# Bias rows of four residual operands: from additions on GpSimd to accumulating DMA transfers

### Which function is being tuned?

```python
x = x + L0(x)   # y = x + relu(x @ Wd + bd) @ Wu + bu;  (y - mean(y)) * rsqrt(var(y) + eps) * g + b
x = x + L1(x)   # additive pooling: masked softmax over one score per row
x = x + L2(x)   # attention, 16 heads, sparse or dense by sequence;  out @ Wo.T + bo
x = x + L3(x)   # y = x + relu(x @ W1 + b1) @ W2 + b2;  (y - mean(y)) * rsqrt(var(y) + eps) * g + b
```

### Which lines change?

`x_sb` and `y_sb` are no longer computed from one loaded copy of x: each is filled with its bias row, broadcast to all rows by a load of SyncE, and then a transfer issued by GpSimd adds x from HBM to it. `x3b` is filled with the last layer's bias row in the same way, and a transfer adds `x3` from SBUF. For `x3` the order is the other way: the spilled operand is loaded as before, and a transfer adds the broadcast row `bo_sb`. The waits of VectorE count the completions of these transfers, 16 each.

```diff
--- before.py
+++ after.py
@@ -192,7 +192,7 @@
         xin = sb("xin", [P, C, S])
         xT = sb("xT", [P, C, S])
         wd_sb, bd_sb, wu_sb = sb("wd_sb", [P, C, P]), sb("bd_sb", [P, 1]), sb("wu_sb", [P, D])
-        bu_sb, g0_sb, be0_sb = sb("bu_sb", [P, D]), sb("g0_sb", [P, D]), sb("be0_sb", [P, D])
+        g0_sb = sb("g0_sb", [P, D])
         z_sb = sb("z_sb", [P, S])
         y_sb = sb("y_sb", [P, T, D])
         stats, mv, rstd = sb("stats", [P, T, 6]), sb("mv", [P, T, 2]), sb("rstd", [P, T])
@@ -244,7 +244,7 @@
         x3b = sb("x3b", [P, T, D])
         idx_i, idx_f, idx_m = y3[:, 0, 0:NH].bitcast(I32), y3[:, 1, 0:NH], y3[:, 2, 0:NH]
         lw1_sb, lb1_sb, lw2_sb = sb("lw1_sb", [P, C, A3]), sb("lb1_sb", [A3, 1]), sb("lw2_sb", [A3 + 1, D])
-        lg_sb, lb_sb = sb("lg_sb", [P, D]), sb("lb_sb", [P, D])
+        lg_sb = sb("lg_sb", [P, D])
         newt, newt3 = sb("newt", [P, T]), sb("newt3", [P, T])
         h3 = sb("h3", [A3 + 1, S])
         stats3, mv3, rstd3 = sb("stats3", [P, T, 6]), sb("mv3", [P, T, 2]), sb("rstd3", [P, T])
@@ -266,7 +266,7 @@
         s_f_read = sem("s_f_read")
         s_z, s_zc, s_y, s_x1, s_x1T, s_x1Tc, s_h, s_hc = (sem(n) for n in (
             "s_z", "s_zc", "s_y", "s_x1", "s_x1T", "s_x1Tc", "s_h", "s_hc"))
-        s_xbu, s_typ, s_pinT = sem("s_xbu"), sem("s_typ"), sem("s_pinT")
+        s_xbu, s_xbe, s_typ, s_pinT = sem("s_xbu"), sem("s_xbe"), sem("s_typ"), sem("s_pinT")
         s_row, s_colf, s_colc, s_arg, s_exp1 = (sem(n) for n in ("s_row", "s_colf", "s_colc", "s_arg", "s_exp1"))
         s_pT, s_pTc, s_u, s_uc, s_pool, s_x2 = (sem(n) for n in ("s_pT", "s_pTc", "s_u", "s_uc", "s_pool", "s_x2"))
         s_x2T, s_x2Tc, s_qk, s_qkc, s_v, s_vc = (sem(n) for n in ("s_x2T", "s_x2Tc", "s_qk", "s_qkc", "s_v", "s_vc"))
@@ -324,7 +324,7 @@
 
 
 
-        LOADW, LOADP, LOADF = 3, 4, 6
+        LOADW, LOADP, LOADF = 3, 3, 6
         FIRST, LAST = 1, B - 1
 
 
@@ -353,10 +353,8 @@
                 for d_, s_ in ((wd_sb[:], at(wd, i).rearrange("(c p) k -> p c k", p=P)), (bd_sb[:], at(bd, i).unsqueeze(1)),
                                (wu_sb[:], at(wu, i))):
                     sp.dma_start(d_, s_).then_inc(s_loadw, 16)
-                if b > 0:
-                    sp.dma_start(x_sb[:], x[b].rearrange("(t p) d -> p t d", p=P)).then_inc(s_loadp, 16)
-                for d_, s_ in ((bu_sb[:], at(bu, i).unsqueeze(0).to_broadcast([P, D])),
-                               (be0_sb[:], at(ln0_b, i).unsqueeze(0).to_broadcast([P, D])),
+                for d_, s_ in ((y_sb[:], at(bu, i).unsqueeze(0).unsqueeze(0).to_broadcast([P, T, D])),
+                               (x_sb[:], at(ln0_b, i).unsqueeze(0).unsqueeze(0).to_broadcast([P, T, D])),
                                (g0_sb[:], at(ln0_g, i).unsqueeze(0).to_broadcast([P, D]))):
                     sp.dma_start(d_, s_).then_inc(s_loadp, 16)
 
@@ -366,8 +364,8 @@
                                   min_val=0, max_val=lw1.shape[0] - 1)
                 src = [at(lw1, i).rearrange("(c p) k -> p c k", p=P), at(lb1, i).unsqueeze(1), at(lw2, i),
                        at(lb2, i).unsqueeze(0), at(lg, i).unsqueeze(0).to_broadcast([P, D]),
-                       at(lb, i).unsqueeze(0).to_broadcast([P, D])]
-                dst = [lw1_sb[:], lb1_sb[:], lw2_sb[0:A3, :], lw2_sb[A3:A3 + 1, :], lg_sb[:], lb_sb[:]]
+                       at(lb, i).unsqueeze(0).unsqueeze(0).to_broadcast([P, T, D])]
+                dst = [lw1_sb[:], lb1_sb[:], lw2_sb[0:A3, :], lw2_sb[A3:A3 + 1, :], lg_sb[:], x3b[:]]
                 w = b
                 after(sp, s_out_sb, w)
                 for d_, s_ in zip(dst, src):
@@ -378,7 +376,7 @@
                 w = b * 16 + 16
                 sp.wait_ge(s_spill, w)
                 after(sp, s_y3in, 2 * b)
-                after(sp, s_x3lb, b)
+                after(sp, s_x3lb, 16 * b)
                 sp.dma_start(x3[:], at(x2_dram, b).rearrange("(t p) d -> p t d", p=P)).then_inc(s_unspill, 16)
 
             def spill(b):
@@ -961,7 +959,6 @@
                 act.wait_ge(s_unlisted, t + 1)
                 act.copy(count_sb[:, t, :], tally(t)[:]).then_inc(s_cnt_read, 1)
 
-            act.dma_start(x_sb[:], x[0].rearrange("(t p) d -> p t d", p=P)).then_inc(s_loadp, 16)
             for sem_, loads in ((s_early, EARLY), (s_pooling, POOLING)):
                 for d_, s_ in loads:
                     act.dma_start(d_, s_).then_inc(sem_, 16)
@@ -1098,7 +1095,7 @@
                 if t in (2, 2.5):
                     k = int(t > 2)
                     if k == 0:
-                        dve.wait_ge(s_xbu, 2 * b + 1)
+                        dve.wait_ge(s_xbu, (b + 1) * 16)
                     dve.wait_ge(s_y, 2 * b + k + 1)
                     y = y_sb[:, 2 * k:2 * k + 2, :].rearrange("p t d -> p (t d)")
                     link(dve.tensor_tensor(y, psP[1 - k][:], y, ALU.add))
@@ -1112,7 +1109,7 @@
                     apply1(y_sb, mv, g0_sb)
                 if t == 6:
                     after(dve, s_pool, 2 * b)
-                    dve.wait_ge(s_xbu, 2 * b + 2)
+                    dve.wait_ge(s_xbe, (b + 1) * 16)
                     apply2(x1, y_sb, rstd, x_sb, lambda ins: ins.then_inc(s_x1, 1))
                 if t == 10:
                     dve.wait_ge(s_typ, b + 1)
@@ -1163,7 +1160,7 @@
             def last_layer(b, t):
                 if t in (12.5, 15.5):
                     k = int(t > 12.5)
-                    dve.wait_ge(s_x3in, b + 1)
+                    dve.wait_ge(s_x3in, (b + 1) * 16)
                     dve.wait_ge(s_x3p, 2 * b + k + 1)
                     r = x3[:, 2 * k:2 * k + 2, :].rearrange("p t d -> p (t d)")
                     dve.tensor_tensor(r, psF[:], r, ALU.add).then_inc(s_x3, 1)
@@ -1184,7 +1181,7 @@
                     dve.wait_ge(s_rstd3, b + 1)
                     apply1(y3, mv3, lg_sb)
                 if t == 27:
-                    dve.wait_ge(s_x3lb, b + 1)
+                    dve.wait_ge(s_x3lb, (b + 1) * 16)
                     apply2(y3, y3, rstd3, x3b, lambda ins: ins.then_inc(s_out_sb, 1))
 
             def slots(b, new, old):
@@ -1339,10 +1336,8 @@
             def biased(b):
 
                 pool.wait_ge(s_loadp, (b + 1) * LOADP * 16)
-                pool.tensor_tensor(y_sb[:], x_sb[:], bc(bu_sb[:], T), ALU.add).then_inc(s_xbu, 1)
-                pool.wait_ge(s_xbu, 2 * b + 1)
-                pool.tensor_tensor(x_sb[:], x_sb[:], bc(be0_sb[:], T), ALU.add).then_inc(s_xbu, 1)
-                pool.wait_ge(s_xbu, 2 * b + 2)
+                pool.dma_start(y_sb[:], x[b].rearrange("(t p) d -> p t d", p=P), accum_op=ALU.add).then_inc(s_xbu, 16)
+                pool.dma_start(x_sb[:], x[b].rearrange("(t p) d -> p t d", p=P), accum_op=ALU.add).then_inc(s_xbe, 16)
 
             def types_for(b):
 
@@ -1390,7 +1385,7 @@
             def residual(b):
                 pool.wait_ge(s_bo, 1)
                 pool.wait_ge(s_unspill, (b + 1) * 16)
-                pool.tensor_tensor(x3[:], x3[:], bc(bo_sb[:], T), ALU.add).then_inc(s_x3in, 1)
+                pool.dma_start(x3[:], bc(bo_sb[:], T), accum_op=ALU.add).then_inc(s_x3in, 16)
 
             def inverse(m, r, new, made, done, n):
 
@@ -1412,7 +1407,7 @@
                 pool.wait_ge(s_x3, 2 * b + 2)
                 pool.wait_ge(s_loadf, (b + 1) * LOADF * 16)
                 after(pool, s_out_sb, b)
-                pool.tensor_tensor(x3b[:], x3[:], bc(lb_sb[:], T), ALU.add).then_inc(s_x3lb, 1)
+                pool.dma_start(x3b[:], x3[:], accum_op=ALU.add).then_inc(s_x3lb, 16)
 
             def iteration(b):
                 p1, p2, f1, f2 = b + 1 < B, b + 2 < B, 0 <= b - 1 < B, 0 <= b - 2 < B
```

### Where does the old version spend its time?

One profiled execution on the slowest core, in us unless ns is written; L12 is line 12 of the kernel. 1 busy time (PEld: TensorE's weight loads), 2 busy tenths in 40 slices (PEclk: granted clock), 3 DMA queues, 4 the chain that ended last, 5 costly groups with the idle time before them and its releaser, 6 DMA issues.

```text
span 924.3 us, 11733 instructions
## 1 busy us (share of the span) xinstructions
PE 692.5 (75%) x2950; PEld 332.5 (36%) x2950; DVE 712.4 (77%) x1903; ACT 319.6 (35%) x651; POOL 337.4 (37%) x495
## 2 busy tenths in 40 slices
PE   4489468788968778976686877789877968866763
PEld 2234234344534344443232332333443434323241
DVE  8788675998898999698866676965898677778642
ACT  1023124445434534243232333452423333423410
POOL 3324222724624852274230533422751051421121
PEclk9589869989989987697686798998987768877855
DMA  6105420643552363126401131311251124211010
GB/s 177 51 24 166 131 52 34 215 90 115 178 120 59 102 190 87 58 102 192 87 2 57 58 131 64 92 35 58 91 157 60 49 102 143 70 58 41 2 63 26
DMA packets 72951, 82.91 MB, mean 90 GB/s; under 512 B 12700, under 2 KB 64676, under 8 KB 72868
## 3 DMA queue, kind: packets, MB, share of 16 engines
q1 hardware_dynamic: 68260, 80.91, 29.3%
q10 hardware_dynamic: 4608, 1.08, 0.6%
HBM read 48.01 MB, written 33.55 MB: 88 GB/s over the span
## 4 chain that ended last, share of the span: by engine, by line
PE 47%; DVE 35%; issue 10%; ACT 4%; POOL 2%; ACTq 1%; DVEq 1%; DMA 0%; POOLq 0%
DVE psS L1034 6%; PE psS L613 5%; PE psP L592 5%; PE psO L649 5%; DVE prob L1047 4%; PE psT L623 4%; DVE y_sb L1090 4%; DVE y L1090 3%; PE psO L635 3%; DVE mx L1034 3%; PE psP L579 3%; DVE y L1094 2%; PE psP L578 2%; PE psF L709 2%; PE psP L513 2%
## 5 line engine op out<-in xcount | busy, mean ns | idle before, releaser
L1034 DVE CUSTOM_DVE_ANT_0 psS<-psS,unlisted 128x256 f32<-128x256 f32 x448 | 176.2, 455 | 54.5 <-PE psS L613 38.8
L613 PE MATMUL psS<-Ks,Qs 96*128 96x256 bf16 (+1 forms) x512 | 114.9, 326 | 127.6 <-DVE mx L1034 126.0
L803 ACT ACTIVATE prob<-psT 128x512 f32<-128x512 f32 x288 | 157.2, 594 | 149.4 <-PE psT L623 130.9
L1047 DVE SCALAR_TENSOR_TENSOR prob<-prob,count_t 128x1024 f32<-128x1024 f32 x112 | 151.0, 1349 | 6.9 <-ACT prob L803 6.3
L1383 POOL CAST nm_parts<-nm 16x128 bf16<-16x128 f32 x32 | 13.7, 430 | 321.6 <-ACT nm L907 321.0
L613 PEld LDWEIGHTS psS<-Ks,Qs 96*128 96x128 bf16 x512 | 46.0, 104 | 206.2 <-DVE mx L1034 149.7
L623 PE MATMUL psT<-Qs,Ks 99*128 99x512 bf16 x288 | 102.8, 433 | 17.0 <-ACT prob L803 13.8
L1034 DVE DVE_READ_ACCUMULATOR2_ANT mx<- 128x1 f32 x512 | 71.9, 140 | 0.0
L649 PE MATMUL psO<-prob,V 128*17 128x512 f32 x448 | 64.8, 705 | 0.8 <-DVE prob L1047 0.8
L1369 POOL TENSOR_TENSOR qk<-qk,parts 128x1024 f32<-128x1024 f32 x15 | 45.5, 3036 | 39.2 <-ACTq L892 38.8
L1034 DVE CUSTOM_DVE_ANT_0 psS<-psS,mask_a 128x512 f32<-128x512 f32 x64 | 43.2, 711 | 17.2 <-PE psS L613 14.8
(11 more groups left out here) (208 smaller groups left out, 1325.6 us busy)
## 6 DMA issues: line engine op xcount, KB each, us to landing
stacks<-parts SPq DMA_DIRECT2D x32, 384.0 KB, 3.1
Qs<-stacks SPq DMA_DIRECT2D x32, 384.0 KB, 4.1
Ks<-stacks SPq DMA_DIRECT2D x32, 384.0 KB, 4.9
stacks<-parts SPq DMA_DIRECT2D x32, 256.0 KB, 2.4
xin<-in_xt SPq DMA_DIRECT2D x8, 512.0 KB, 5.2
x_spill<-x SPq DMA_DIRECT2D x8, 512.0 KB, 2.8
stacks<-parts SPq DMA_DIRECT2D x32, 128.0 KB, 1.8
x<-x_spill SPq DMA_DIRECT2D x8, 512.0 KB, 3.8
```

The costliest lines, as they stand in the source:

```text
L613: pe.matmul(scores_at(t, wide), Qs[0:KR, h, t * P:(t + 1) * P], Ks[0:KR, h, 0:n], start=True, stop=True)\
L803: act.activation(prob_at(h, k, wide), psT[k % 2][:], ACT.Exp).then_inc(s_exp, each)
L1034: dve.tensor_tensor_reduce(s, s, mask[:, t, 0:n], 1.0, NEG, ALU.add, ALU.max, mx[:, (h // 4) % 2, h % 4, t:t + 1]).then_inc(s_max, 1)
L1047: dve.scalar_tensor_tensor(out=p, in0=p, scalar=-NEG, in1=by, op0=ALU.min, op1=ALU.mult).then_inc(s_wmul, 1)
```

### How fast was the old version?

| what | value |
|---|---|
| median of 3 executions | 936.11 us (926.29 to 987.93) |
| the profiled execution, its time and its span | 926.34 us, 924.3 us |
| mean granted clock of TensorE | 0.822 |
| busy: PE, DVE, ACT, POOL | 692.5, 712.4, 319.6, 337.4 us |
| chain that ended last | PE 47%, DVE 35%, issue 10%, ACT 4%, POOL 2% |
| the four additions, 8 each: L1344, L1342, L1415, L1393 | 24.4, 22.5, 21.7, 19.9 us busy |
| moved by DMA | 82.91 MB in 72951 packets, mean 90 GB/s |

### What happened to the run time?

Slower: a run takes 4.1% more time than it did.

The changed kernel takes 960.61 us (median of 4 executions, 955.35 to 962.56) against 932.0 us before (median of 4, 926.29 to 987.93). The ratio is 1.041, 95% interval 1.0354 to 1.0466: slower by 4%. The prediction had 944 us.

The account below looks back on a forecast made before the run. VectorE and TensorE, passing work to and fro, were taken to bound the kernel. -19 + 22 + 5 + 3 = +11 us on 936.11, less 3 as the profiled execution took 926.34: 944 us, range 915 to 975.

Parts of the forecast that it names:

- freed VectorE time: Removing four GpSimd additions per sequence frees VectorE about 4 us each, 32 for eight; 60% returns: 19 us less.
- the residual's wait: The transfer adding the bias row to x3 lands at 8 us, holding VectorE 4 us per sequence; 70% of 32 shows: +22 us.
- a later start: The first sequence's operand arrives later, costing about 5 us at the start.
- crowding by additional broadcasts: 1.1 MB more of broadcast per sequence crowd the stack loads, a further 3 us or so in all.
- For the first-layer operands and for x3b there is time enough: Accumulating transfers, estimated at 8 us each, arrive in time for the first-layer operands and x3b; only the residual's does not.
- The other side: Accumulating transfer lands in some 4 us, residual's wait vanishes, freed VectorE time stays: near 915 us; faster by over 2%: 0.19.

### Why was the prediction wrong: 512 KB of a broadcast row is not 512 KB of data?

The forecast was 944 us, within 2% of before, from four terms that make +11 us: freed VectorE time -19, the residual's wait +22, a later start +5, crowding by additional broadcasts +3. Measured: 960.61 us against 932.0, slower by 4.1% in the ratio. The main cause is the term that the forecast made smallest: the wide broadcast loads of the bias rows. With those of the first layer made narrow again, its 2.39% of loss went to nothing (ratio 0.9989).

**The broadcasts, forecast +3 us: the failed step.** The prediction had "1.1 MB more of broadcast per sequence" crowd the stack loads by 3 us in all, and derived that figure from no row. But a load that spreads one 1 KB row of HBM over 128 partitions and 4 blocks ran at 76 to 79 GB/s, where plain loads reached 297 GB/s. So 1.15 MB more per sequence (three rows, 384 KB more each) take some 15 us to arrive, as an estimate from that rate, and not 4. Loads that SyncE issued behind them waited: at one sequence the stack loads landed after 17 and 19 us instead of 6. The 4 KB rows that TensorE needs for its transposed scores, on ScalarE's queue, landed after 3.7 us in the median instead of 1.7. GpSimd, which may issue the accumulating transfers only when the broadcasts have landed, waited 74.9 us for first-layer loads instead of 29.4, and VectorE's wait for scores rose from 53.6 to 80.5 us, of which some 8 come with the missing additions. With only the first layer's two operands changed the kernel was slower by 2.39%; with the same accumulating transfers but narrow loads of the bias rows it was at 0.9989 of the kernel before. The wide broadcasts of these two operands thus cost 2.5%, some 23 us. x3b in the same manner cost 1.09%, 10 us. That a plain load of as many more bytes would have cost less is concluded from the two rates; it was not run.

**"For the first-layer operands and for x3b there is time enough": failed with it.** For the accumulating transfers it held after the start, but not for the broadcasts that go before them. At the second sequence GpSimd stood 25.9 us for them instead of 16.4, and the chain that ended last passes through this wait. At the last sequence TensorE stood 4.8 us for the broadcast into x3b, as it waits for all loads of the last layer together; with x3b alone changed that wait was 4.9 us of the 10.

The rate could have been read from the trace before: three narrow broadcasts of 128 KB each, issued some 0.45 us apart, landed 3.8, 5.1 and 6.4 us after issue. So one lands about 1.75 us behind the other, 128 KB each: 75 GB/s, beside 3.8 us for a whole 512 KB of x.

**The start, forecast +5 us.** VectorE reached the first layer's output of the first sequence at 45.82 us instead of 33.95, 11.9 us later. This is the broadcasts again: GpSimd could issue the first accumulating transfer only at 26.20 us, against 17.68 with narrow rows, where VectorE was only 2.1 us late. How much of it survives to the end is not shown: with the first sequence left as before, the changed first layer took 940.5 us and not 946.5, but the executions of the two overlap.

**The residual, forecast +22 us.** The prediction had VectorE wait 4 us at each sequence for the transfer that adds the attention's bias row. The wait exists, but that transfer lands 5.8 us after issue and not 8, so VectorE waits 1.7 us each at five of the eight sequences, 8.6 in all. Changing the residual alone made the kernel slower by 0.48%, 4.4 us (interval 1 to 8), its own freed VectorE time included. The mechanism was right and its size far too large. Two errors of size, this one upwards and the broadcasts downwards, hid each other in the sum.

**The freed VectorE time, forecast -19 us.** That additions on GpSimd stretch VectorE's operations was right: four scalar_tensor_tensor operations took 3.93 us beside one and 1.84 without, and VectorE's busy time fell by 36 us where the prediction had counted 32. The Trainium skill, "SBUF — State Buffer", section "SBUF: two separate sides", says that a VectorE operation with two SBUF inputs and a GpSimd operation that reads SBUF exclude each other on the shared port pair; this trace agrees, the stall of 2.1 us being nearly the addition's length of 2.41. But with all four additions left out the kernel gained 1.45%, 13.4 us, or 36% of the 36.8 us freed and not 60%: VectorE then waits more for TensorE, 61.7 us for scores instead of 53.6. The interval of that gain, 7 to 20 us, just reaches the forecast of 19.

**The other side, 915 us and over 2% faster if the accumulating transfer lands like a plain one.** It was a rival about the wrong transfer. With only the first layer changed and its broadcasts narrow, the kernel equals the one before. And leaving the additions out with nothing in their place gained 1.45% (0.77 to 2.13), so over 2% was hardly within reach by any transfer.

What stays open: whether the broadcast is slow because 512 packets read one HBM row, or for another property of such a load; no run tells these apart. It is not for want of free DMA engines, since the rate was 79 GB/s in a stretch where they were 53% busy. The clock is the other open end. TensorE's busy time rose from 692.5 to 711.0 us for the same instructions, at a granted clock of 0.800 instead of 0.822, and this is part of the delay in the trace. The profiled execution with the first layer alone changed had the same clock as the kernel before, 0.822, and a span of 934.0 us against 924.3, so 9.7 us are lost without a lower clock. The other executions of that kernel had clocks of 0.804 to 0.815 and took 944.7 to 960.1 us. How much of the loss goes through the clock, and whether the waits lower it, no run shows.

### What carries over to other kernels?

Before a bias row is widened by a broadcast load, read from the trace what a broadcast costs there: the spacing at which neighbouring ones land, not the bytes. An operand that its user never waits for may still set the time. Loads issued behind it on the same queue land after it, small transfers of another queue landed later too, and an engine that waits for a group of loads waits for the slowest of them, though it may not need that one. An addition that GpSimd does beside VectorE can cost VectorE nearly its whole length (2.1 us of 2.41 here), but only part of that returns at the end, here about a third.

### What did the runs show of the hardware that was not expected?

- Broadcast of one HBM row of 1 KB into SBUF: 76 GB/s where the DMA engines were fully busy and 79 GB/s where they were 53% busy; plain loads, with packets of 0.6 KB in the mean against 1 KB: 297 GB/s.
- An accumulating transfer of 512 KB issued by GpSimd lands 4.9 us (x3 from SBUF onto x3b), 5.8 us (the bias row from SBUF onto x3) or 6.1 us (x from HBM) after issue, against 3.8 for a plain load: dearer than a plain one, but cheaper than a wide broadcast (9.2 us).
- Issuing it keeps GpSimd busy for a third to more than half of the addition that it replaces: 0.93 us of 2.71 for `x3b`, 1.83 us of 3.05 for `x_sb`, in the mean.
- While broadcasts run, issuing another transfer can take long: three issues of ScalarE in a row took 5.58 us where the median of one is 0.611, and ScalarE's next copy began after 5.80 us of standing still. The DMA engines were 53% busy from 466 to 472 us, so they were not full. A single issue took up to 2.74 us after the change, up to 1.52 before and up to 1.37 with narrow rows. The issues (first line) and the copy, kernel after:

```profile
466.72 5.58 ACTq L809 DMA_DIRECT2D Qs<-nm_parts  x3
472.34 0.59 ACT L918 COPY fT<-psP 128x512 f32<-128x512 f32 x1 [5.80 <-issue]
```
